# Expert pages of 128 rows, full pages of three batches numbered first and computed while the fourth batch is routed

**Profile.** The page is one execution under the profiler, slowest core; times in us unless marked ns, Lnnn a source line. Parts: engine busy times, 40 slices in busy tenths (PEclk is TensorE's granted clock), DMA queues, the critical chain, the costliest instruction groups (busy, mean ns, idle before and its releaser), DMA issues.

```text
span 2212.1 us, 35274 instructions
## 1 busy us (share of the span) xinstructions
PE 1640.0 (74%) x9612; PEld 1090.3 (49%) x9612; DVE 1491.1 (67%) x3681; ACT 1468.7 (66%) x3672; POOL 327.8 (15%) x1060
## 2 busy tenths in 40 slices
PE   3655656667888888788787887887688888683992
PEld 2433334444555555555455554554455556453881
DVE  3878988887878878677788777777743232523335
ACT  5888887778888878777788777778543434330220
POOL 1121211111111111111111111112100000211006
PEclk8777777789899999899899998998789898886996
DMA  3000000000000000000000000000000152101234
GB/s 98 13 11 9 25 9 13 11 20 20 16 25 18 16 16 25 23 16 16 32 18 19 16 26 22 16 11 18 8 11 20 46 196 78 48 23 38 86 96 133
DMA packets 60558, 75.26 MB, mean 34 GB/s; under 512 B 5760, under 2 KB 53376, under 8 KB 60032
## 3 DMA queue, kind: packets, MB, share of 16 engines
q1 hardware_dynamic: 57216, 63.99, 9.4%
q0 software_dynamic: 3072, 8.39, 1.2%
HBM read 51.39 MB, written 20.97 MB: 33 GB/s over the span
## 4 chain that ended last, share of the span: by engine, by line
PE 39%; issue 26%; DVE 23%; ACT 6%; POOL 3%; DVEq 2%; DMA 1%; POOLq 0%; SPq 0%; ACTq 0%
PE sc L577 7%; PE os_ps L591 5%; PE pt L583 5%; PE bank_b L742 4%; DVE next L1061 4%; PE ox_ps L591 3%; DVE below L1050 3%; DVE neg_max L1108 3%; DVE ps_sb L1099 2%; PE sc L826 2%; PE bank_a L568 2%; PE bank_a L567 2%; POOL y_pick L540 1%; DVE below L1058 1%; PE bank_a L601 1%
## 5 line engine op out<-in xcount | busy, mean ns | idle before, releaser
L854 ACT ACTIVATE side_unused<-s_sb,neg_cut 128x512 bf16<-128x512 f32 x512 | 366.2, 736 | 0.0
L1108 DVE TENSOR_REDUCE neg_max<-sc 128x1 f32<-128x512 f32 x256 | 164.4, 684 | 219.0 <-PE sc L577 218.9
L877 ACT ACTIVATE px_sb<-sc,neg_max 128x512 f32<-128x512 f32 x256 | 174.6, 692 | 206.6 <-DVE neg_max L1108 206.6
L1099 DVE SCALAR_TENSOR_TENSOR ps_sb<-s_sb,found,ps_sb 128x512 f32<-128x512 f32 x256 | 181.6, 746 | 121.6 <-issue 89.7
L846 ACT ACTIVATE s_sb<-sc 128x512 f32<-128x512 f32 x256 | 151.2, 602 | 140.3 <-PE sc L577 140.2
L583 PE MATMUL pt<-ident,ps_sb 128*128 128x128 f32 x1024 | 152.2, 292 | 99.7 <-ACT px_T L889 51.2
L591 PE MATMUL os_ps<-ps_T,vs_sb 128*64 128x256 f32 x1024 | 183.7, 521 | 37.5 <-DVE rows_ok L1080 37.5
L858 ACT ACTIVATE side<-s_sb,neg_cut 128x512 bf16<-128x512 f32 x256 | 183.8, 726 | 22.4 <-POOL neg_cut L446 22.4
L583 PEld LDWEIGHTS pt<-ident,ps_sb 128*128 128x128 f32 x1024 | 117.2, 148 | 158.7 <-issue 92.2
L583 PE MATMUL pt<-ident,px_sb 128*128 128x128 f32 x1024 | 167.2, 312 | 36.2 <-ACT px_sb L877 34.8
L889 ACT COPY px_T<-pt 128x512 f32<-128x512 f32 x256 | 139.6, 601 | 73.3 <-PE pt L583 71.9
(11 more groups left out here) (227 smaller groups left out, 3467.4 us busy)
## 6 DMA issues: line engine op xcount, KB each, us to landing
ws_pair<-w_self SPq DMA_DIRECT2D x96, 128.0 KB, 2.0
wx_pair<-w_cross SPq DMA_DIRECT2D x96, 128.0 KB, 2.0
x_pages<-blank SPq DMA_DIRECT2D x2, 2944.0 KB, 15.6
x_page<-x_pages SPq DMA_DIRECT2D x23, 256.0 KB, 2.8
y_rows<-y_page SPq DMA_DIRECT2D x23, 256.0 KB, 2.1
w_gu<-w_gate_up SPq DMA_DIRECT2D x8, 512.0 KB, 5.0
x_T<-xT SPq DMA_DIRECT2D x4, 512.0 KB, 4.1
x_res<-x SPq DMA_DIRECT2D x4, 512.0 KB, 4.1
```

The source lines that it names most:

```text
L854: ins = nc.scalar.activation(side_unused[:, i, :], s_sb[:, j, i, :], ACT.Sign, bias=neg_cut[:, j, c, i:i + 1], scale=1.0, accum_out=sides[ ...
L877: nc.scalar.activation(px_sb[:, k, :], sc[h][:], ACT.Exp, bias=neg_max[:, k:k + 1], scale=1.0, accum_out=sumx[:, pair % 2, at:at + 1]).the ...
L1099: nc.vector.scalar_tensor_tensor(out=ps_sb[:, i, :], in0=s_sb[:, g % RING, i, :], scalar=found[:, g % RING, 1, i:i + 1], in1=ps_sb[:, i, : ...
L1108: nc.vector.tensor_reduce(neg_max[:, k:k + 1], sc[h][:], AX.X, ALU.max, negate=True).then_inc(max_ready, 1)
```

**Old kernel.**

- profiled execution, its own time / its span: 2213.82 us / 2212.1 us
- busy TensorE / VectorE / ScalarE / GpSimd: 74% / 67% / 66% / 15%
- mean granted TensorE clock: 0.863
- last output tile of attention ends on TensorE: 1996.6 us
- last batch normalised by VectorE: 2000.6 us
- last batch's slots known, its 8 scatters issued: 2022.4 us, 2033.1 us
- first page turned, last page's down product ends: 2037.4 us, 2170.3 us
- gathers issued: first, last: 2155.0 us, 2197.1 us

**Computes.**

```python
logits = hidden @ gate_w.T                       # 2048 tokens x 8 experts
p = softmax(logits); w, idx = top_k(p, 2); w = w / (sum(w) + 1e-9)
gate, up = split(einsum('th,ehq->teq', hidden, gate_up_proj))   # 256 + 256
y = einsum('teq,eqh->teh', silu(gate) * up, down_proj)
out = layernorm(x + sum over the chosen experts of w * y)
```

**Change tried.** Pages shrink from 256 to 128 rows, so there are 39 in place of 23. The full pages of batches 0 to 2 get the first numbers, then one page per expert for what those batches leave over, then the pages of the rest. The first 17 pages (FIRST) hold only rows of batches 0 to 2. They are loaded once these rows are scattered, and the page loop starts at once after attention. Batch 3 is transposed and its logits, counts and slots are computed between pages: TensorE's part at g = 2, 3 and 7, VectorE's in slices before pages 4 to 14. The routing chain of batches 0 to 2 is cut into slices over steps SORT + 1 to SORT + 6. The copy of a page's weights moves from VectorE to ScalarE. Gate and up of a page share one PSUM bank. The early gathers wait for 32 pages (EARLY_PAGES) of 39, before for 19 of 23. `blank` is a third of its size and is sent three times; `wo_s` and `bo_s` move to the memory that self-attention frees.

```diff
-    PAGE = 2 * P
+    PAGE = P
     PAGES = NU * P * TOP_EXPERTS // PAGE + E - 1
     ROWS = PAGES * PAGE
-    EARLY_PAGES = (NU - NT) * P * TOP_EXPERTS // PAGE + E - 1
-    DEEP = 4
+    EARLY_ROWS = (NU - NT) * P * TOP_EXPERTS
+    FIRST = (EARLY_ROWS - E * (PAGE - 1) + PAGE - 1) // PAGE
+    EARLY_PAGES = EARLY_ROWS // PAGE + E
+    BLANK = PAGES // 3
+    DEEP = 6
     K_TOP = max(1, int(0.1 * T))
     ROUNDS = (K_TOP + 7) // 8
     KTH = (K_TOP - 1) % 8
@@ -54,6 +57,7 @@
     LAST = NG + SHIFT
     FREE = NG + 2 * NT + 1
     SORT = NG + LAG + NT + 1
+    DRAIN = LAST
...
-                x2_T = se("x2_T", [P, DC, NU, P])
+                x2_T = se("x2_T", [P, DC, NT, P])
+                x_page = se("x_page", [P, DEEP, D])
+                page_T = se("page_T", [P, 2, DC, PAGE])
+                w_page = se("w_page", [P, 2, DC, 2 * F])
...
             def load_page(g):
+                sp.wait_ge(rows_sent, 2 * (EARLY if g < FIRST else NU) * 16)
                 after(sp, page_turned, g - DEEP + 1)
-                sp.dma_start(x_page[:, g % DEEP], x_pages[g * PAGE:(g + 1) * PAGE, :].rearrange("(h p) w -> p h w", p=P)).then_inc(page_loaded[g % DEEP], 16)
+                sp.dma_start(x_page[:, g % DEEP], x_pages[g * PAGE:(g + 1) * PAGE, :]).then_inc(page_loaded[g % DEEP], 16)
...
-                if p == SORT + B + 2:
-
-                    pool.wait_ge(blank_sent, 48)
+                if p == SORT + 6:
+
+                    pool.wait_ge(blank_sent, 64)
                     for b in range(B - 1):
                         pool.wait_ge(moe_loaded[b], 16)
                     scatter_rows(0, 0, EARLY)
...
-            def find_logits(b):
+            def turn_rows(b, banks):
 
                 for q in range(DC):
                     for i in range(NT):
-                        last = nc.tensor.transpose(pt[q][:, i * P:(i + 1) * P], xk[:, b * NT + i, q * P:(q + 1) * P], ident[:])
+                        last = nc.tensor.transpose(banks[q][:, i * P:(i + 1) * P], xk[:, b * NT + i, q * P:(q + 1) * P], ident[:])
                 last.then_inc(nt_ready, 1)
+
+            def find_logits(b):
+
                 pe.wait_ge(nt_copied, DC * (B + b + 1))
-                for i in range(b * NT, (b + 1) * NT):
+                for i in range(NT):
                     for c in range(DC):
-                        last = nc.tensor.matmul(logits[:, i, :], x2_T[:, c, i, :], gw[:, c, :], start=(c == 0), stop=(c == DC - 1))
+                        last = nc.tensor.matmul(logits[:, b * NT + i, :], x2_T[:, c, i, :], gw[:, c, :], start=(c == 0), stop=(c == DC - 1))
                 last.then_inc(logits_ready, 1)
...
+                if 0 <= p - SORT + 1 < B - 1:
+                    find_logits(p - SORT + 1)
                 turn_cross(p, 2 * c - 1)
+                if p == SORT + 3:
+                    count_places(0, 0, EARLY)
...
-                    find_logits(b)
-                if p == SORT + B + 1:
-                    count_places(0, 0, EARLY)
-
-            pe.wait_ge(x2_ready, NT * B)
-            find_logits(B - 1)
-            count_places(1, EARLY, NU)
-
...
-            pe.wait_ge(slots_ready, 4)
+                    turn_rows(b, pt)
+                if p in (DRAIN + 1, DRAIN + 2):
+                    turn_page(p - DRAIN - 1)
+
+            pe.wait_ge(slots_ready, 1)
             pe.wait_ge(weights_loaded, 2 * E * 16)
-            turn_page(0)
             experts = {}
             for g in range(PAGES + 1):
-                if g + 1 < PAGES:
+                if g == 3:
+                    find_logits(B - 1)
+                if 2 <= g + 1 < PAGES:
                     turn_page(g + 1)
+                if g == 7:
+                    count_places(1, EARLY, NU)
+                if g == FIRST:
+                    pe.wait_ge(slots_ready, 2)
+                    pe.wait_ge(experts_listed, 1)
                 if g < PAGES:
-                    experts[g] = pe.value_load(expert_i[0:1, g:g + 1], min_val=0, max_val=E - 1)
+                    listed = expert_first if g < FIRST else expert_i
+                    experts[g] = pe.value_load(listed[0:1, g:g + 1], min_val=0, max_val=E - 1)
                     pe.wait_ge(w_copied, g + 1)
                     pe.wait_ge(turned_copied, g + 1)
                     after(pe, act_ready, g - 1)
                     for f in range(2 * FC):
-                        bank = (gates, ups)[f // FC][g % 2]
-                        at = f % FC * PAGE
                         for c in range(DC):
-                            last = nc.tensor.matmul(bank[:, at:at + PAGE], w_page[:, g % 2, c, f * P:(f + 1) * P],
+                            last = nc.tensor.matmul(sc[g % 2][:, f * PAGE:(f + 1) * PAGE], w_page[:, g % 2, c, f * P:(f + 1) * P],
                                                     page_T[:, g % 2, c, :], start=(c == 0), stop=(c == DC - 1))
                     last.then_inc(gu_ready, 1)
+                if g == 2:
+
+                    pe.wait_ge(x2_ready, NT * B)
+                    pe.wait_ge(turned_copied, g + 2)
+                    turn_rows(B - 1, pt)
                 if g:
                     n = g - 1
                     pe.wait_ge(act_ready, n + 1)
                     after(pe, y_copied, n - 1)
-                    for h in range(2):
-                        for c in range(FC):
-                            last = nc.tensor.matmul(results[n % 2][:, h * D:(h + 1) * D], act_T[:, n % 2, c, h * P:(h + 1) * P],
-                                                    w_dn[:, bass.ds(experts[n], 1), c, :], start=(c == 0), stop=(c == FC - 1))
+                    for c in range(FC):
+                        last = nc.tensor.matmul((ox_ps, bank_a)[n % 2][:, 0:D], act_T[:, n % 2, c, :],
+                                                w_dn[:, bass.ds(experts[n], 1), c, :], start=(c == 0), stop=(c == FC - 1))
                     last.then_inc(down_ready, 1)
...
+            def fetch_weights(g):
+
+                if g == FIRST:
+                    act.wait_ge(experts_listed, 1)
+                listed = expert_first if g < FIRST else expert_i
+                e = act.value_load(listed[0:1, g:g + 1], min_val=0, max_val=E - 1)
+                after(act, gu_ready, g - 1)
+                nc.scalar.copy(w_page[:, g % 2].rearrange("p c f -> p (c f)"),
+                               w_gu[:, bass.ds(e, 1)].rearrange("p o c f -> p (o c f)")).then_inc(w_copied, 1)
+
+            act.wait_ge(slots_ready, 1)
+            act.wait_ge(weights_loaded, 2 * E * 16)
             copy_page(0)
+            fetch_weights(0)
             for g in range(PAGES + 1):
                 if g + 1 < PAGES:
                     copy_page(g + 1)
+                    fetch_weights(g + 1)
                 if g < PAGES:
                     act.wait_ge(gu_ready, g + 1)
                     after(act, hid_ready, g - 1)
-                    nc.scalar.activation(th[:, g % 2].rearrange("p c t -> p (c t)"), gates[g % 2][:], ACT.Tanh, scale=0.5).then_inc(th_ready, 1)
+                    nc.scalar.activation(th[:, g % 2].rearrange("p c t -> p (c t)"), sc[g % 2][:, 0:FC * PAGE], ACT.Tanh, scale=0.5).then_inc(th_ready, 1)
+                if g == 2:
+                    copy_x2(B - 1, pt)
                 if g:
                     n = g - 1
                     act.wait_ge(down_ready, n + 1)
                     after(act, page_sent[n % DEEP], 16 * (n // DEEP))
-                    nc.scalar.copy(y_page[:, n % DEEP].rearrange("p h d -> p (h d)"), results[n % 2][:]).then_inc(y_copied, 1)
+                    nc.scalar.copy(y_page[:, n % DEEP], (ox_ps, bank_a)[n % 2][:, 0:D]).then_inc(y_copied, 1)
+                if g == 3:
+                    route_exp(1, EARLY, NU)
...
+                if p == SORT + 1:
+                    centre(0, 0, EARLY)
+                if p == SORT + 2:
+                    rank_ties(0, EARLY)
+                if p == SORT + 3:
+                    split_choices(0, EARLY)
+                if p == SORT + 4:
+                    count_rows(0, 0, EARLY)
+                if p == SORT + 5:
+                    find_offsets(0)
+                    list_experts(0)
+                if p == SORT + 6:
+                    weigh_choices(0, EARLY)
...
+                if p == SORT + 1:
+                    find_best(0, 0, EARLY)
+                if p == SORT + 2:
+                    choose(0, 0, EARLY)
+                if p == SORT + 3:
+                    sum_tiles(0, 0, EARLY)
+                if p == SORT + 4:
+                    find_bases(0)
+                if p == SORT + 5:
+                    place_rows(0, 0, EARLY)
...
-                if p == SORT + B - 1:
-                    centre(0, 0, EARLY)
-                if p == SORT + B:
-                    choose(0, 0, EARLY)
-                if p == SORT + B + 1:
-                    split_choices(0, EARLY)
-                    place_rows(0, 0, EARLY)
-                    weigh_choices(0, EARLY)
-
-            centre(1, EARLY, NU)
```

(142 more changed lines are left out.)

63 lines of the change are left out of this document (24 added, 39 removed).

**Forecast.** The prediction saw one serial path: last output tiles, routing, page loop, gather. Pages and tail end at 2204 us, less 15 for sliced routing and logits: 2189 us span, about 2184 median, 8 in 10 between 2160 and 2217.

**Outcome.** Change in run time: -2.5%.

The changed kernel takes 2149.24 us, the median of 4 runs (2147.58 to 2157.99), against 2207.37 us: ratio 0.9749, 95% interval 0.9713 to 0.9785, 58 us faster. (A ratio is here always a kernel's time over that of the kernel before, run beside it.) The forecast was 2184 us with a range of 2160 to 2217: the direction was right, the gain more than twice as large.

What follows compares the result with a forecast made beforehand.

Steps and rivals of the forecast that it cites:

- Pages start at about 1997 us in place of 2037.: Between attention's last output tile and page 0: pages of the first three batches fill the 40 us gap on TensorE.
- The last batch's own work in the loop: The last batch's row transposes, logits and counts stay on TensorE inside the page loop, about 6 us.
- A page of 128 rows costs 4.4 us, 39 of them 172 us, 43 more than before.: Page loop on TensorE: matmuls start every 0.417 us, against 0.433 for 256 columns, so half a page is not half price.
- the pages take back what the overlap gives: Page loop: 43 us more of pages cancel the gain; the last page ends near 2176 us, against 2170.
- The tail shrinks from 42 to 28 us.: After the last page: 24 early gathers, started 31 us ahead, are done; late eight, landing and last norm remain, ending at 2204.
- Slices of the early routing bring 15 us net of what they still expose.: VectorE in attention: slices behind single maxima hide all but 3 or 4 us of a 17 us delay; 15 us with logits.
- the logits 2 us less waiting: Logits in attention: 2 us less waiting, counted within the 15 us gain from the early routing.
- The clock may fall under 128-column matmuls, +35 us.: Page loop, strongest rival: at low clock ten pages take about 7.9 us each, giving 2219 us; slower by over 1% 0.17.

Runs made afterwards that it cites:

- small pages alone: Changed kernel with early routing back in three pieces and the last batch routed ahead of the page loop; 2206.14 us, ratio 0.9989 to the kernel before.

**Why the prediction was right on the overlap and wrong on the price of a page.**

The main cause of the 58 us is the overlap. Before, TensorE stood nearly still for 43 us between the last output tile of attention and the first expert page, while the last batch was routed, scattered and loaded; the changed kernel computes pages of the other batches in that time. With the last batch routed ahead of the page loop again and all else as changed, the kernel took 2187.0 us against 2149.2, and page 0 came 43.6 us after the last tile. The second cause is the routing of batches 0 to 2 in slices: with it in pieces again, 2174.6 us. The parts, each from a kernel without it to a kernel with it, by their ratios to the kernel before, times 2208 us, with what the intervals of the two ratios leave open:

| part | ratio | us |
|---|---|---|
| last batch routed between pages | 0.9890 to 0.9749 | -31, give or take 9 |
| early routing in slices | 0.9989 to 0.9890 | -22, give or take 6 |
| pages of 128 rows, with their numbering and the weight copy on ScalarE | 1 to 0.9927 | -16, give or take 3 |
| transposes and logits of batches 0 to 2 in earlier steps | 0.9927 to 0.9989 | +14, give or take 5 |
| sum | 1 to 0.9749 | -55, give or take 8 |

Taken in the other order, the overlap is worth 34 us (0.9989 to 0.9836) and the slices 19 (0.9836 to 0.9749). The third row is a bundle: no run has small pages without the weight copy on ScalarE or the new numbering.

*Pages start at about 1997 us in place of 2037.* Right: the first gate/up matmul started with the end of the last output tile, 13 us earlier still, as that tile came earlier.

The last batch's own work in the loop was put at 6 us; with it taken out again the loop up to the first gather was 7 us shorter (99.3 against 106.3).

*A page of 128 rows costs 4.4 us, 39 of them 172 us, 43 more than before.* This is the step that failed, and with it the sentence that the pages take back what the overlap gives. A page costs 2.87 us, the 39 of them 112 us, 17 less than the 129 us before. The price came from a value projection in which a 128-column f32 matmul starts every 0.417 us. Every second of its matmuls contracts over 64 rows, and that costs the difference: with those filled up to 128 rows by zeros it fell to 0.223 us, and the kernel before became 36 us faster. The page's matmuls all have 128 rows and take 0.22 us. The right rows stood in the same trace: the self-attention projection, 128 rows throughout, starts a matmul every 0.22 us. The Trainium skill, page "TensorE: Matmul & The Clock Gate", section "LDWEIGHTS (loading the stationary operand)", says that a load's time goes by its columns and not by its rows. This trace agrees for the load itself, as the groups of loads in the window 1760 to 1800 of the kernel before show:

```profile
L567 PEld LDWEIGHTS bank_a<-wx_pair,ctx_T 128*128 128x128 f32 x8 | 1.2, 188 | 0.7 <-issue 0.4
L568 PEld LDWEIGHTS bank_a<-wx_pair,ctx_T 64*128 64x128 f32 x8 | 1.2, 184 | 0.5
```

A load over 128 rows takes 188 ns, one over 64 rows 184 ns. What nearly doubled was the distance between matmuls when the row count changes from one to the next: there a load began only after the loads of the matmul before had ended, 0.42 us behind their start, and with all rows filled 0.22 us behind it, while they still ran. The same page, section "What happens when you issue a matmul", says that a load is pulled ahead of running matmuls if row groups do not conflict or if it goes to the background buffer. Why that fails where the row count changes is not shown by these runs, and none has a longer stream over 64 rows alone to compare.

*The tail shrinks from 42 to 28 us.* Missed, as a consequence of the page price: 24 early gathers of 1.26 us take 30 us, and with a page at 2.87 us they start only 16 us ahead of the last page's store. GpSimd is still issuing them for 14 us after it, and 41 us stand behind the last page as before. From the first gather to the end it is 57 us in every kernel run here with either page size. So only the 32 pages ahead of the first gather count, 92 us of TensorE where 19 pages of 256 rows took 107; the last seven are hidden behind GpSimd.

*Slices of the early routing bring 15 us net of what they still expose.* Right in mechanism. Put back in pieces, the kernel took 2174.6 us, 19 to 25 us more; the larger piece alone holds the maxima for 18 us. The slices show for about 3 us in the changed kernel, where 3 or 4 were forecast. The forecast also gave the logits 2 us less waiting, and there the sign was wrong: placed in earlier steps, transposes and logits wait 12.8 us, most of it for a copy and a load that are not ready, against 5.0 us, and the kernel with small pages alone became 12 to 14 us faster when they were put back. That attention ended 13 us earlier, near the 15 forecast, is therefore luck: a gain larger than forecast less a loss that was not.

*The clock may fall under 128-column matmuls, +35 us.* It did not: 0.98 over the first 32 pages. The clock was low where TensorE stood idle, 0.56 in the 44 us that the overlap fills.

With the page at 2.87 us (-60) and the tail at 41 us (+13) the same sum gives 2142 us of span in place of 2189, against 2146.5 measured.

**What to carry to other kernels.**

- Before pricing a matmul from another line's rows, compare all of its shape, the contraction rows of its neighbours in the stream too. An odd chunk of 64 rows between chunks of 128 nearly doubled the price of both (0.417 against 0.223 us), and padding it with zeros gained 36 us of 2210.
- A wait that one engine spends on another's chain is filled by work that doesn't depend on it, cut so that each slice fits behind a wait that is already there. Where a part is moved ahead, look up whether its inputs are ready at the new place: here that gave back 14 us.
- After a stage gets faster, look for the engine that takes over: once the gathers start, 57 us pass to the end in every kernel here, 43 of them GpSimd's issues, and faster late pages bring nothing.
- Two traces can differ by 8 us in a stage whose instructions are the same, when the granted clock was another in one of them. Compare medians of several executions before a difference of that size is given a cause.

**What the runs showed of the hardware.**

- f32 matmuls of 128 columns keep pace with their 128-column weight loads: records are 0.111 us apart, against 0.217 us for 256 columns, at a clock of 1.00. Halving the columns halved the price here.
- Going back and forth between contractions of 128 and 64 rows costs 0.19 us for each 128-column f32 matmul (0.417 against 0.223 us), in both directions alike.
- An indirect gather or scatter of 128 rows takes GpSimd 1.25 to 1.27 us from one to the next (0.95 us busy and 0.30 us of issue), a few up to 1.5 us. The median busy time of a gather was 0.95 us in all seven kernels.
